# An attention and mixture-of-experts kernel: first matmul of each job of row maxima issued once, with register loads, weight loads, routing work and two f32 matmuls changed beside it

## The chip, the cores and the metric

The kernel runs on one core of a Trainium2 chip. The metric is the device time of one execution in microseconds (us). A profile of one execution gives the time of every instruction on the engines: TensorE (PE in the tables; PEld is its loading of weights), VectorE (DVE), ScalarE (ACT), GpSimd (POOL) and SyncE (SP, which issues transfers). A small "q" behind an engine's name (DVEq, SPq) marks what its sequencer does: register loads, address arithmetic, issuing of transfers.

## The reference

Four sequences of 1024 tokens with 128 features go through one transformer block:

```python
k, q, v = x @ Wk.T, x @ Wq.T, x @ Wv.T            # 16 heads of 8 features
k, q = layernorm(k, kln_g, kln_b), layernorm(q, qln_g, qln_b)   # per head
att = softmax(where(causal, -inf, (q * E**-0.25) @ (k * E**-0.25).T))
x = layernorm(x + (att @ v) @ Wo.T + bo)
logits = x @ router_w.T + expert_bias                # 160 experts
top_w, top_idx = top_k(sigmoid(logits), 8)           # weights normed, times 2.5
routed = sum over the 8 experts of top_w * (silu(x @ w_gate[e].T) @ w_down[e].T)   # 128 -> 64 -> 128
shared = silu(x @ w_gate_shared.T) @ w_down_shared.T
out = layernorm(x + routed + shared)
```

The softmax needs the maximum of each row of scores ahead of the exponentials; the router needs for every token its eight experts and, for every expert, the list of its tokens.

## The kernel before

**Three stages.** `project` (L129) makes queries, keys and values. `attend` (L843) runs 16 units, four head groups (g = 0 to 3) of four batches; each unit is 40 tiles of scores (k = 0 to 39). `finish` (L1432) turns the experts' weights, applies them to pages of tokens, and gathers the results.

**A unit of attention.** Before the exponentials of a unit, the maxima of its score rows are made one unit ahead: 38 jobs of matmuls into PSUM (`score_block`, L1281), each taken by one maximum of VectorE (`take`, L1168) out of a ring of banks. In batches 1 to 3, `score_block` issues the first matmul of each job twice (L1296 to L1298, `again`); the second, at L1299, overwrites the same columns. Then come, tile by tile, the scores again in turned form (`score_tile`, L1307), ScalarE's exponentials (L1121), POOL's causal masks on the diagonal tiles (L1079), and the matmuls with the values (`add_values`, L1320), which wait for the masks.

**Work beside the tiles.** While batch b goes through attention, batch b - 1, in two chunks of 512 tokens, is projected, normed and routed beside it. Constants `K_...` (L943 to L947) say at which tile of a unit each step is issued on each engine. In g = 0 and g = 1 each chunk gets its output projection, its norm and its scores for the experts (`Route.score`, L586: an f32 matmul with one row for the bias, L593, and one with the router's weights). In g = 2 the experts' counts are made (`plan`, L727), pages are placed (`place_experts`, L744), and the first chunk's tokens get their ranks within their experts (`Route.rank`, L606: bf16 matmuls with 0/1 matrices and an f32 one with one row for the experts' base, L617); VectorE packs (`pack`, L766), sorts (`sort_slots`, L785) and makes row numbers (`work_rows`, L795). In g = 3 the second chunk follows. POOL then scatters the tokens to their experts' pages, one indirect transfer for 128 rows (`scatter`, L547, issued at L555; 64 per batch, at the 16 tiles of `K_SCATTER`, at most one per tile), in program order with the masks. SyncE (L1023) issues in each unit the clearing of pages, stores of x1 or of the page names (`store_te`), and loads for the next units. Batch 3's own routing is done in the front of `finish`.

**The front of the finish.** SyncE loads the experts' weights in 20 loads into four buffers (`load_w`, L1560): four loads, the stores of x1, the other loads (L1612 to L1618). The buffers lie in tiles that the page steps use later (`xg`, `y`, `rows`). TensorE turns them (`turn_w`, L1879), ScalarE keeps them (`keep_w`, L1685), and the routing of batch 3 goes on beside it.

**Page steps.** There are 152 steps: 36 per batch for pages of tokens, eight pages of one expert each per step, and two per batch for the shared expert. For each step VectorE copies the weights of seven of its eight pages to a staging buffer (L1773) and ScalarE the eighth; the expert's number is a register read from the table of page names in the chip. Every fourth step one register load fetches four steps' names: 28 registers for VectorE (L1767), four for ScalarE (L1704). `NAMED` (L1513) is that four. `dve.snap` (L1771) turns a register into an address. TensorE multiplies gate (L1942) and down (L1962) with the staged weights; it turns the tokens at L1972. From the second batch's steps on, pieces of the gather and of the sum over eight experts of the batch before (`add_up`, L1785; POOL's gathers at L1651) are done beside the steps; the rest of it is the tail.

Of the kernel before, what the change touches and what calls it, by code (L numbers as in the profile page):

```python
# [11 lines left out]
P = 128  # L12
# [71 lines left out]
def build(nc, x, Wk, Wq, Wv, Wo, bo, kg, kb, qg, qb, rw, eb, wg, wd, wgs, wds, consts, out):  # L84
    ctx = ExitStack()
    with ctx:
# [23 lines left out]
        moe = Moe(sem, sb, dram)  # L110

        attn = ExitStack()
        with attn:
# [10 lines left out]
            attend(nc, sem, passed, loads, qk_stored, cst, v_all, q6, k6, o_ring, route)  # L124

        finish(nc, sem, passed, cst, sgT, sdT, o_ring, moe, route, wg, wd, out)
# [280 lines left out]
class Moe:  # L407


    def __init__(self, sem, sb, dram):  # L410
# [11 lines left out]
        self.chosen = sb("chosen", [P, P], BF16)  # L422
        self.minus = sb("minus", [P, 1])
# [23 lines left out]
        self.e = arena.take(CT * EXPERTS)  # L447
        self.key = [arena.take(CT * EXPERTS) for _ in range(2)]
# [30 lines left out]
        self.moe_consts = sem("moe_consts")  # L479

# [21 lines left out]
class Route:  # L502
# [83 lines left out]
    def score(self, pe, c, h):  # L586
# [19 lines left out]
    def rank(self, pe, c, h):  # L606
        s, m = self.s, self.m
        pe.wait_ge(m.base_ready, 3 * (c // CPB) + 3)
        s.wait_free(pe, ("k", c, h))
        for a in range(2):  # L610
# [6 lines left out]
            done = self.nc.tensor.matmul(to, self.cst[0:1, C_ONE:C_ONE + P], m.base[0:1, :], start=False, stop=True)  # L617
# [109 lines left out]
    def plan(self, dve, b):  # L727
# [3 lines left out]
        if b:  # L731
            dve.wait_ge(m.base_ready, 3 * b)
# [11 lines left out]
    def place_experts(self, dve, b):  # L744
        m = self.m
        dve.wait_ge(m.base_ready, 3 * b + 1)
# [3 lines left out]
        dve.wait_ge(m.base_ready, 3 * b + 2)  # L750
        self.nc.vector.tensor_scalar(m.base[:, :], m.base[:, :], float(PAGE << UPPER), float(FIRST << UPPER), ALU.mult, ALU.add
                                     ).then_inc(m.base_ready, 1)

    def name_pages(self, dve, b):
        m = self.m
        dve.wait_ge(m.mask_ready, CPB * (b + 1))
        dve.wait_ge(m.slots_sorted, 4 * b + (1 if b < BATCH - 1 else 3))
# [8 lines left out]
    def pack(self, dve, c, n):  # L766
# [6 lines left out]
        if n == 0:  # L773
            dve.wait_ge(m.mask_ready, CPB * (c // CPB + 1))
            if c % CPB and c < CHUNKS - CPB:
                dve.wait_ge(m.te_ready, 3 * (c // CPB) + 2)
# [66 lines left out]
def attend(nc, sem, passed, loads, qk_stored, cst, v_all, q6, k6, o_ring, route):  # L843
# [4 lines left out]
    with ctx:  # L848
# [38 lines left out]
        masked = sem("masked")  # L887
        prob_used = sem("prob_used")
# [56 lines left out]
        K_COUNT, K_PLACE, K_NAME = 2, 5, 25  # L945
        K_RANK, K_PACK, K_SORT, K_ROWS = {2: (9, 12), 3: (3, 6)}, {2: (14, 18), 3: (8, 12)}, {2: (16, 20), 3: (10, 14)}, {2: 22, 3: 16}
        K_SCATTER = (0, 1, 4, 12, 13, 16, 17, 24, 26, 27, 29, 30, 32, 33, 35, 36)  # L947

        def chunk_beside(b, g):
            return CPB * (b - 1) + g % 2 if b else None  # L950

        def s_beside(b, g, k):
            c = chunk_beside(b, g)
            if c is None:
                return []
# [1065 lines left out]
```

## Time and profile before

| | before |
|---|---|
| median of 2 runs | 1390.12 us (1386.88 to 1393.36) |
| the profiled execution | 1384.3 us |
| its span in the trace | 1382.6 us |
| granted clock, mean | 0.842 |
| attention, batch 0 to batch 3 | to 762.6 us |
| front of the finish | 762.6 to 846.5 us |
| page steps | 847 to 1284 us |
| the rest of the gather | to the end |

The span is what lies between the first and the last instruction; the execution's own time is 1.7 us more. In a table of stretches, PEclk 1.00 is TensorE's full clock of 2.4 GHz and 0.50 is 1.2 GHz. In lists of instructions, square brackets give how long the engine had idled before and what ended that.

### The profile page before, as it was taken

How to read it: one execution, taken by the hardware profiler on the slowest of the kernel's cores; microseconds unless marked ns; L12 is line 12 of the kernel's file. 1: busy time of each engine (PE TensorE's matmuls, PEld its weight loads, DVE VectorE, ACT ScalarE, POOL GpSimd, SP SyncE). 2: the span in 40 equal slices, each digit the busy share in tenths (PEclk: the TensorE clock that was granted, in tenths of full speed). 3: DMA queues.
4: the chain of work that ended last, by engine and by line, in shares of the span. 5: the costliest groups of instructions: out<-in, count | busy, mean ns of one | idle time of the engine just before them, and what ended most of it. 6: DMA issues, size and time to landing. Idle time of an engine off the chain costs nothing. (4 is left out here: it accounts for less than half of the span.)

```text
span 1382.6 us, 31476 instructions
## 1 busy us (share of the span) xinstructions
PE 1062.8 (77%) x11008; PEld 607.9 (44%) x11008; DVE 841.4 (61%) x2623; ACT 700.2 (51%) x1486; POOL 664.9 (48%) x735
## 2 busy tenths in 40 slices
PE   6619999999999999999987697787777777767100
PEld 3304334444444444444432475565555555555100
DVE  1759888875777758778731252555665665656333
ACT  4620767654556545556464356666555555555100
POOL 5000122210256545556455577714746747575775
PEclk9965899997899979999977669899788788898555
DMA  3681143320234313342221667777667666676321
GB/s 125 225 269 43 53 158 122 120 96 10 102 130 150 119 34 124 127 144 106 96 104 36 171 172 228 256 236 246 213 218 238 196 215 215 218 227 206 109 59 54
DMA packets 152821, 206.26 MB, mean 149 GB/s; under 512 B 44790, under 2 KB 76252, under 8 KB 152668
## 3 DMA queue, kind: packets, MB, share of 16 engines
q1 hardware_dynamic: 134876, 166.50, 36.9%
q0 software_dynamic: 17792, 37.78, 9.1%
q8 instruction: 88, 1.44, 0.4%
q14 instruction: 65, 0.53, 0.1%
HBM read 89.64 MB, written 114.30 MB: 148 GB/s over the span
## 5 line engine op out<-in xcount | busy, mean ns | idle before, releaser
L1174 DVE TENSOR_REDUCE top<-ps_top 128x1 f32<-128x512 f32 (+1 forms) x512 | 307.5, 649 | 96.2 <-PE ps_top L1299 51.2
L1121 ACT ACTIVATE prob<-ps_s 128x512 f32<-128x512 f32 (+1 forms) x512 | 265.4, 575 | 158.2 <-PE ps_s L1316 102.2
L1651 POOL DMA_INDIRECT rows<-expert_out,idx x256 | 268.4, 1049 | 135.1 <-issue 75.8
L1773 DVE TENSOR_SCALAR late<-w_all 128x192 f32 x1008 | 197.6, 266 | 178.9 <-issue 142.6
L555 POOL DMA_INDIRECT expert_in<-x_ring,idx x256 | 254.0, 992 | 83.3 <-issue 68.8
L1299 PE MATMUL ps_top<-k,q 56*128 56x512 bf16 (+3 forms) x768 | 233.4, 356 | 29.5 <-DVE causal L1260 28.1
L1316 PE MATMUL ps_s<-q,k 56*128 56x512 bf16 (+3 forms) x768 | 207.9, 346 | 6.7 <-ACT prob L1121 2.9
L1942 PE MATMUL bank<-late 128*64 128x64 f32 x2304 | 115.9, 253 | 98.0 <-DVE late L1773 93.9
L1079 POOL TENSOR_SCALAR_AFFINE_SELECT prob<-prob 128x512 f32<-128x512 f32 x128 | 81.9, 648 | 216.1 <-ACT prob L1121 127.5
L1332 PE MATMUL ps_o<-prob,v_now 128*32 128x512 f32 (+3 forms) x1536 | 177.6, 537 | 3.4 <-ACT prob L1121 1.8
L1942 PEld LDWEIGHTS bank<-late 128*64 128x64 f32 x2304 | 95.2, 160 | 128.8 <-issue 116.9
L1297 PE MATMUL ps_top<-k,q 56*128 56x512 bf16 (+3 forms) x399 | 128.0, 369 | 10.2 <-DVE top L1174 8.0
L1316 PEld LDWEIGHTS ps_s<-q,k 56*128 56x128 bf16 x768 | 57.4, 95 | 155.3 <-issue 60.8
L1972 PE MATMUL bank<-cst,xg 128*128 128x128 f32 x608 | 115.4, 320 | 12.5 <-DMA xg<-expert_in 9.6
L1962 PE MATMUL ps_d<-late 64*64 64x128 f32 x2304 | 115.0, 320 | 0.0
L1302 PE MATMUL ps_top<-causal,pick 64*128 64x128 bf16 x512 | 111.2, 236 | 0.0
L1749 ACT ACTIVATE late<-bank 128x256 f32<-128x256 f32 x152 | 58.9, 388 | 101.1 <-PE bank L1942 99.2
L1755 ACT COPY y<-ps_d 128x512 f32<-128x512 f32 x144 | 84.4, 587 | 46.1 <-PE ps_d L1962 44.8
L1299 PEld LDWEIGHTS ps_top<-k,q 56*128 56x128 bf16 x768 | 71.5, 99 | 65.7 <-DVE causal L1260 29.0
L1744 ACT COPY late<-bank 128x512 f32<-128x512 f32 x152 | 89.6, 590 | 17.2 <-PE bank L1972 17.0
L1303 PE MATMUL ps_top<-causal,pick 64*128 64x64 bf16 x512 | 98.1, 202 | 0.0
L1972 PEld LDWEIGHTS bank<-cst,xg 128*128 128x128 f32 x608 | 74.3, 158 | 45.3 <-issue 30.2
(214 smaller groups left out, 1379.3 us busy)
## 6 DMA issues: line engine op xcount, KB each, us to landing
expert_in<-zeros SPq DMA_DIRECT2D x16, 2304.0 KB, 10.5
xg<-expert_in SPq DMA_DIRECT2D x144, 256.0 KB
expert_out<-y SPq DMA_DIRECT2D x144, 256.0 KB
q<-q_split SPq DMA_DIRECT2D x32, 224.0 KB
k<-k_split SPq DMA_DIRECT2D x32, 224.0 KB
expert_in<-x_ring,idx POOLq DMA_INDIRECT x256, 2.3
rows<-expert_out,idx POOLq DMA_INDIRECT x256
q_split<-part SPq DMA_DIRECT2D x8, 384.0 KB, 2.6
```

Source lines behind the costliest of these rows:

```text
L555: pool.indirect_dma_start(m.xs[c // CPB], bass.IndirectOffsetOnAxis(ap=m.idx[:, t, k:k + 1], axis=0), m.x1_ring[:, c % (2 * CPB), t % CT, ...
L1121: act.activation(prob[:, slot + heads[0], 0:n], bank[:, 0:n], ACT.Exp).then_inc(prob_ready, 1)
L1174: nc.vector.reduce_max(top[:, heads[0], cols[0]:cols[0] + 1], scored, AX.X).then_inc(top_taken, 1)
L1297: nc.tensor.matmul(bank[:, end - w:end], q6[g][half, h // 2, i * P:(i + 1) * P], k6[g][half, h // 2, j0:j0 + w], start=True, stop=True)
L1299: done = nc.tensor.matmul(bank[:, end - w:end], q6[g][half, h // 2, i * P:(i + 1) * P], k6[g][half, h // 2, j0:j0 + w], start=True, stop=n ...
L1316: done = nc.tensor.matmul(bank[:, at * n:(at + 1) * n], k6[g][half, h // 2, j * P:(j + 1) * P], q6[g][half, h // 2, (c + 1) * CH - n:(c + ...
L1332: done = nc.tensor.matmul(ps_o[VPAD * h:VPAD * (h + 1), CH - n:CH], v_now[g % 2][:, j, VW * h:VW * h + VPAD], prob[:, (GH * m + h) % PROBS ...
L1651: pool.indirect_dma_start(rows[t % 3][:, k, :], None, m.ys[t // KT], bass.IndirectOffsetOnAxis(ap=m.idx[:, t, k:k + 1], axis=0)).then_inc( ...
L1773: done = nc.vector.tensor_scalar(w_st[n % WST][:, q, :], of[:, bass.ds(e, 1), :].rearrange("p o w -> p (o w)"), 1.0, None, ALU.mult)
L1942: done = nc.tensor.matmul(ps_h[n % 2][a // 2 * INTER:(a // 2 + 1) * INTER, cols], w_st[n % WST][:, CT * h + a, GATE_AT[a // 2]:GATE_AT[a / ...
L1962: done = nc.tensor.matmul(ps_d[n % 2][h * PAGE:(h + 1) * PAGE, a // 2, cols], hT[n % 2][rows_, tokens], w_st[n % WST][rows_, CT * h + a, D ...
L1972: done = nc.tensor.transpose(ps_xT[n % 2][:, a * P:(a + 1) * P], xg[n % XG][:, a, :], cst[:, C_ID:C_ID + P])
```

## The change

Five things are changed.

1. Register loads of page names: VectorE loads the eight registers of one step at every step, ScalarE one register at every step.
2. Weights' loads: buffers and loads move to a class `Weights`; SyncE issues loads 0 and 1 in unit g = 0 of attention's batch 3, loads 2 and 3 in g = 1. In the finish it issues loads 4 and 5, the two stores of x1, and the rest.
3. Placing: ranks, packing, sorting and row numbers of both chunks are in g = 2; the page names are stored in g = 3. Scatters may be issued at 22 tiles of a unit: 14 per batch in g = 2, 22 in g = 3, 22 in the next g = 0, six in g = 1. Attention issues 164 of them.
4. bf16: the bias is split into three bf16 rows, which lie 32 rows apart in a table of 96, and added by one bf16 matmul with ones; the base is split into two bf16 rows. VectorE makes the splits: at the start of attention, and with two more operations in `place_experts`.
5. `score_block` issues each first matmul once.

The diff, cut to its core:

```diff
@@ attend: score_block @@
-            def score_block(b, g, u, n, again=False):
+            def score_block(b, g, u, n):
...
-                        if again and end == w:
-                            nc.tensor.matmul(bank[:, end - w:end], q6[g][half, h // 2, i * P:(i + 1) * P],
-                                             k6[g][half, h // 2, j0:j0 + w], start=True, stop=True)
...
-                            score_block(b2, g2, u2, n, b > 0)
+                            score_block(b2, g2, u2, n)
@@ Route.score, Route.rank @@
-            self.nc.tensor.matmul(to, self.cst[0:1, C_ONE:C_ONE + P], self.eb_row[0:1, :], start=True, stop=False)
+            self.nc.tensor.matmul(to, m.plain[0:96, :], m.bias[:, :], start=True, stop=False)
...
-            done = self.nc.tensor.matmul(to, self.cst[0:1, C_ONE:C_ONE + P], m.base[0:1, :], start=False, stop=True)
+            for n in range(2):
+                done = self.nc.tensor.matmul(to, m.plain[0:1, :], m.base_parts[n][0:1, :], start=False, stop=n == 1)
@@ place_experts @@
+        dve.wait_ge(m.base_ready, 5 * b + 3)
+        self.nc.vector.tensor_copy(m.base_parts[0][:, :], m.base[:, :]).then_inc(m.base_ready, 1)
+        dve.wait_ge(m.base_ready, 5 * b + 4)
+        self.nc.vector.tensor_tensor(m.base_parts[1][:, :], m.base[:, :], m.base_parts[0][:, :], ALU.subtract).then_inc(m.base_ready, 1)
@@ attend: tiles at which steps are issued @@
-        K_COUNT, K_PLACE, K_NAME = 2, 5, 25
-        K_RANK, K_PACK, K_SORT, K_ROWS = {2: (9, 12), 3: (3, 6)}, {2: (14, 18), 3: (8, 12)}, {2: (16, 20), 3: (10, 14)}, {2: 22, 3: 16}
-        K_SCATTER = (0, 1, 4, 12, 13, 16, 17, 24, 26, 27, 29, 30, 32, 33, 35, 36)
+        K_COUNT, K_PLACE, K_NAME = 2, 5, 30
+        K_RANK = {8: (0, 0), 10: (0, 1), 17: (1, 0), 19: (1, 1)}
+        K_PACK, K_SORT = {12: (0, 0), 14: (0, 1), 21: (1, 0), 24: (1, 1)}, {13: (0, 0), 15: (0, 1), 22: (1, 0), 25: (1, 1)}
+        K_ROWS = {16: 0, 27: 1}
+        K_SCATTER = (0, 1, 4, 5, 12, 13, 16, 17, *range(24, 38))
@@ attend: SyncE, batch @@
+                    elif g < GROUPS - 1:
+                        for n in range(weights.BUFS)[2 * g:2 * g + 2]:
+                            weights.load(sp, n)
@@ attend: VectorE, ahead of the first row maxima @@
+            nc.vector.tensor_copy(m_.plain[:, :], cst[:, C_ONE:C_ONE + P]).then_inc(m_.moe_consts, 1)
+            nc.vector.memset(m_.bias[:, :], 0.0).then_inc(bias_made, 1)
+            for n in range(3):
+                whole = route.eb_row[:, :] if n == 0 else rest[n - 1]
+                dve.wait_ge(bias_made, 3 * n + 1)
+                nc.vector.tensor_copy(part, whole).then_inc(bias_made, 1)
+                dve.wait_ge(bias_made, 3 * n + 2)
+                nc.vector.tensor_copy(m_.bias[32 * n:32 * n + 1, :], part[32 * n:32 * n + 1, :]).then_inc(bias_made, 1)
+                if n < 2:
+                    nc.vector.tensor_tensor(rest[n], whole, part, ALU.subtract).then_inc(bias_made, 1)
+                    dve.wait_ge(bias_made, 3 * n + 4)
@@ finish: SyncE @@
-            for n in range(WN):
-                load_w(n)
+            for n in range(weights.BUFS, weights.BUFS + 2):
+                weights.load(sp, n)
             for c in C:
                 route.store_x1(sp, c)
-            for n in range(WN, W_LOADS):
-                load_w(n)
+            for n in range(weights.BUFS + 2, W_LOADS):
+                weights.load(sp, n)
@@ finish: ScalarE, stage @@
-                if i % NAMED == 0:
-                    act.reg_load(experts_of, te_row[b].rearrange("o (n q) -> o n q", q=PAGES)[:, i:i + NAMED, PAGES - 1])
+                act.reg_load(expert_of, te_row[b][0:1, PAGES * i + DVE_PAGES:PAGES * (i + 1)])
@@ finish: VectorE, stage @@
-                if i % NAMED == 0:
-                    dve.reg_load(experts_of, te_row[b].rearrange("o (n q) -> o n q", q=PAGES)[:, i:i + NAMED, 0:DVE_PAGES])
+                dve.reg_load(experts_of, te_row[b][0:1, PAGES * i:PAGES * (i + 1)])
```

## Rows read from the trace of the kernel before

**Rows 1.** Stretches: us, busy us (xcount) by engine, PEclk, DMA share, GB/s.

```profile
168.00:197.50 29.50, 28.25 (x280) 12.11 (x280) 24.37 (x46) 20.83 (x44) 5.43 (x9) 1.00 0.33 113
258.80:298.90 40.10, 38.92 (x344) 18.90 (x342) 30.72 (x73) 23.48 (x48) 8.04 (x13) 1.00 0.28 97
299.00:347.50 48.50, 47.32 (x344) 22.19 (x342) 30.91 (x73) 23.77 (x48) 6.69 (x12) 0.79 0.22 75
347.60:390.30 42.70, 40.43 (x342) 18.38 (x340) 32.31 (x75) 23.03 (x46) 14.48 (x19) 0.88 0.29 99
390.40:430.00 39.60, 38.60 (x350) 18.25 (x348) 28.46 (x63) 22.84 (x46) 22.61 (x27) 0.96 0.35 118
430.00:597.50 167.50, 159.93 (x1376) 75.65 (x1372) 123.34 (x284) 92.95 (x188) 91.57 (x107) 0.94 0.33 113
597.50:755.10 157.60, 144.26 (x1122) 62.76 (x1116) 90.64 (x225) 91.01 (x187) 91.73 (x106) 0.90 0.29 102
762.60:846.50 83.90, 64.41 (x374) 50.92 (x374) 29.44 (x105) 41.90 (x97) 57.91 (x59) 0.76 0.72 187
```

**Rows 2.** TensorE in time: start, duration, operation; a repeated first matmul.

```profile
290.10 0.39 PE L1297 MATMUL ps_top<-k,q 56*128 56x512 bf16 x1
290.32 0.38 PE L1299 MATMUL ps_top<-k,q 56*128 56x512 bf16 x1
```

**Rows 3.** A stretch at low clock; and, in time, the matmul ahead of another.

```profile
320.80:341.20 20.40, 20.40 (x117) 9.90 (x118) 9.97 (x26) 6.91 (x13) 0.64 (x1) 0.50 0.01 2
...
684.00 0.39 PE L1297 MATMUL ps_top<-k,q 56*128 56x512 bf16 x1 [1.39 <-DVE top L1174]
```

**Rows 4.** Groups, shapes apart: xcount | busy us, mean ns | idle before.

```profile
L1297 PE MATMUL ps_top<-k,q 56*128 56x512 bf16 x255 | 84.5, 394 | 5.3 <-DVE top L1174 4.2
...
L1297 PE MATMUL ps_top<-k,q 56*128 56x384 bf16 x84 | 29.3, 362 | 2.7 <-DVE top L1174 1.8 <-DVE top L1176 0.8
```

**Rows 5.** TensorE in order of time, ranks in a unit of batch 3.

```profile
721.09 0.53 PE L617 MATMUL ps_s<-base,cst 1*128 1x160 f32 x2
721.56 0.24 PE L613 MATMUL ps_s<-late,chosen 128*128 128x160 bf16 x1
721.64 0.23 PE L614 MATMUL ps_s<-late,before 128*128 128x160 bf16 x1
```

**Rows 6.** VectorE: the group of packing; in time, set-up of attention.

```profile
L782 DVE SCALAR_TENSOR_TENSOR late<-late 128x640 uint32<-128x640 uint32 x8 | 6.5, 818 | 9.0 <-ACT late L648 9.0
...
102.60 0.22 DVE L1263 TENSOR_SCALAR chosen<-cst 128x128 bf16<-128x128 f32 x1
```

**Rows 7.** GpSimd at attention's end, TensorE's turns of weights, in time.

```profile
752.88 0.95 POOL L555 DMA_INDIRECT expert_in<-x_ring,idx  x1 [0.30 <-issue]
753.85 1.28 POOL L537 TENSOR_TENSOR late<-late,bo_row 128x512 f32<-128x512 f32 x1
...
767.70 0.69 PE L1885 MATMUL bank<-cst,rows 128*128 128x128 f32 x2 [13.81 <-DMA rows<-L_ffn_w_down]
...
788.59 0.69 PE L1885 MATMUL bank<-cst,rows 128*128 128x128 f32 x2 [4.20 <-DMA rows<-L_ffn_w_down]
```

**Rows 8.** Page steps, L1773 alone: us, DVE busy (xcount), PEclk, DMA, GB/s.

```profile
849.00:939.90 90.90, 49.48 (x252) 0.90 0.74 239
939.90:1281.30 341.40, 148.02 (x756) 0.83 0.68 219
```

**Rows 9.** Register loads: xcount, ns minimum/median/maximum, first to last start.

```profile
L1767 DVEq TENSOR_LOAD <-o_ring x36: 4393/5116/7002, 845.0 to 1269.3; - x36
...
L1704 ACTq TENSOR_LOAD <-o_ring x36: 887/990/1759, 849.5 to 1271.4; - x36
```

**Rows 10.** TensorE's groups of the page steps: busy us, mean ns, idle before.

```profile
L1942 PE MATMUL bank<-late 128*64 128x64 f32 x2304 | 115.9, 253 | 98.0 <-DVE late L1773 93.9
...
L1972 PE MATMUL bank<-cst,xg 128*128 128x128 f32 x608 | 115.4, 320 | 12.5 <-DMA xg<-expert_in 9.6
...
L1962 PE MATMUL ps_d<-late 64*64 64x128 f32 x2304 | 115.0, 320 | 0.0
```

More of the change, by code:

```diff
@@ L109, in build @@
         o_ring = sb("o_ring", [P, 2, KT, P])
-        moe = Moe(sem, sb, dram)
+        moe = Moe(sem, sb, dram, cst)
+        weights = Weights(sem, sb, wg, wd)
         attn = ExitStack()
@@ L447, in __init__ @@
         self.e = arena.take(CT * EXPERTS)
+        self.base_parts = [self.e[:, n * EXPERTS // 2:(n + 1) * EXPERTS // 2].bitcast(BF16) for n in range(2)]
         self.key = [arena.take(CT * EXPERTS) for _ in range(2)]
@@ L479, in __init__, with load, wait @@
         self.moe_consts = sem("moe_consts")
+class Weights:
+    TURNED = 4
+    STEPS = EXPERTS // TURNED
+    LOADED = 2 * TURNED
+    LOADS = EXPERTS // LOADED
+    BUFS = 4
+    def __init__(self, sem, sb, wg, wd):
+        self.wg, self.wd = wg, wd
+        self.xg, self.y, self.rows = sb("xg", [P, 4 * CH]), sb("y", [P, 3 * CH]), sb("rows", [P, 3 * TOPK * P])
+        size = CT * P + (self.LOADED + 1) * INTER
+        parts = [self.rows[:, 0:size], self.rows[:, size:2 * size], self.xg[:, 0:size], self.y[:, 0:size]]
+        self.g_nat = [one[:, 0:CT * P].rearrange("p (n h) -> p n h", h=P) for one in parts]
+        self.d_nat = [one[:, CT * P:] for one in parts]
+        self.loaded = [sem(f"wn_loaded{n}") for n in range(self.BUFS)]
+        self.turned = sem("weights_turned")
+    def load(self, sp, n):
+        k, first = n % self.BUFS, max(n * self.LOADED - 1, 0)
+        if n >= self.BUFS:
+            sp.wait_ge(self.turned, 2 * (n - self.BUFS) + 2)
+        sp.dma_start(self.g_nat[k], self.wg.rearrange("e i h -> (e i) h")[n * self.LOADED * INTER:(n + 1) * self.LOADED * INTER, :]
+                     .rearrange("(n p) h -> p n h", p=P)).then_inc(self.loaded[k], 16)
+        if n == 0:
+            sp.dma_start(self.d_nat[0][:, 0:INTER], self.wd[0]).then_inc(self.loaded[0], 16)
+        sp.dma_start(self.d_nat[k].rearrange("p (e i) -> p e i", i=INTER)[:, first - n * self.LOADED + 1:, :],
+                     self.wd[first:(n + 1) * self.LOADED, :, :].rearrange("e h i -> h e i")).then_inc(self.loaded[k], 16)
+    def wait(self, pe, n):
+        k = n // 2 % self.BUFS
+        pe.wait_ge(self.loaded[k], 32 * (n // 2 // self.BUFS + 1) + (16 if k == 0 else 0))
 class Ring:
@@ L986, in attend @@
                 for k in K_SCATTER:
-                    ready = CT * TOPK * (CPB * (b - 1) + (0 if g < 2 else 1 if g == 2 or k <= K_ROWS[3] + 1 else 2))
-                    if g == 2 and k <= K_ROWS[2] + 1:
-                        ready -= CT * TOPK
-                    if n < ready:
+                    chunks = CPB if g == 3 else sum(k > rows_at[c] + 1 for c in range(CPB)) if g == 2 else 0
+                    if n < CT * TOPK * (CPB * (b - 1) + chunks):
                         scatter_at[b, g, k] = n
@@ L1429, in start, with finish @@
                 sp.dma_start(dst[HALF * e:HALF * e + HROWS, :, :], rows[:, GH * g + e:GH * (g + 1):2, bass.ds(b * SEQ, SEQ)]).then_inc(self.done[g], 16)
-def finish(nc, sem, passed, cst, sgT, sdT, o_ring, m, route, wg, wd, out):
+def finish(nc, sem, passed, cst, sgT, sdT, o_ring, m, route, weights, out):
     ctx = ExitStack()
@@ L1485, in finish @@
         ps_xT, ps_h = banks[0:2], banks[2:4]
-        wn_loaded = [sem(f"wn_loaded{s}") for s in range(WN)]
-        w_turned = sem("weights_turned")
+        w_turned = weights.turned
         w_kept2 = sem("weights_kept")
@@ L1682, in _ @@
         def _(act):
-            experts_of = [act.alloc_register(f"late_expert{n}") for n in range(NAMED)]
+            expert_of = act.alloc_register("late_expert")
             def keep_w(n):
@@ L1759, in _ @@
         def _(dve):
-            experts_of = [dve.alloc_register(f"expert{n}_{q}") for n in range(NAMED) for q in range(DVE_PAGES)]
+            experts_of = [dve.alloc_register(f"expert{q}") for q in range(PAGES)]
             def stage(n):
@@ L1879, in turn_w @@
             def turn_w(n):
-                k, part = n // 2 % WN, n % 2
-                pe.wait_ge(wn_loaded[k], 32 * (n // 2 // WN + 1) + (16 if k == 0 else 0))
+                k, part = n // 2 % weights.BUFS, n % 2
+                weights.wait(pe, n)
                 if n >= 2:
```

99 lines of the change are left out of this document (41 added, 58 removed).

## The prediction

> **What bounds the kernel now.** I read first the table of stretches [rows 1], cut at the borders of attention units, and ask of each unit which engine is full. The unit of batch 0, which issues no matmul twice, is full on TensorE (PE, 28.25 of 29.50 us). So are the units of batch 1, group by group: 38.92 of 40.10, 47.32 of 48.50, 40.43 of 42.70, 38.60 of 39.60. VectorE (DVE) has 30.72, 30.91, 32.31 and 28.46 us of work in them; it is the next engine. Batches 2 and 3 repeat the pattern, and in batch 3 GpSimd (POOL) works until the end. The second thing to see there is the granted clock: 1.00 in some units, 0.79 or 0.88 in others. The row of one low stretch [rows 3] shows 20.40 us at 0.50, that is at 1.2 of 2.4 GHz, with PE always busy; the matmul at 684.00, two us ahead of another such stretch, began after 1.39 us of idling behind VectorE's row maxima. I take what such low stretches return from this: PE does in one us there about 0.55 of what it does in one us at 2.4 GHz.
>
> Next the page steps, read by the seven copies of each (L1773) and by their register loads (L1767). A step is 2.53 us in the first stretch (90.90 us, 252 copies, 36 steps) and 3.16 us in the second, where pieces of the tail are done beside it (341.40 us, 756 copies, 108 page steps, with the shared expert's own steps in that time) [rows 8]. One load of 28 registers has a median of 5.116 us [rows 9], 1.28 us per step: VectorE's sequencer can issue no copy meanwhile, and the matmuls that need the copies waited 93.9 us for them [rows 10]. Steps are thus set by VectorE's queue: load plus about 1.2 us of issuing, and about 1.65 us with pieces.
>
> **The first matmuls, once.** Each of the 12 units of batches 1 to 3 has 38 jobs (399 duplicates in all, as the last unit looks ahead to none). A duplicate of 512 columns holds PE from 290.10 to 290.32, 0.22 us [rows 2]; with 384 columns I take three quarters, 0.165, and for the 60 smaller ones at most 0.11: 255 x 0.22 + 84 x 0.165 + 5.4 = 75 us, 7.2 per unit [rows 4]. Of PE's work all of it goes; of the time less, since VectorE becomes the next bound.
>
> **bf16 matmuls.** A one-row f32 matmul of 160 columns takes 0.47 us (721.09 to 721.56), a bf16 one 0.08 (721.56 to 721.64) [rows 5]. Four biases become one bf16 matmul each: 1.6 us less in each g = 0 and g = 1 unit. In each chunk's ranks four become two times two bf16: 1.25 less a chunk. VectorE gets two small operations per batch (0.5 us), and ahead of attention ten dependent ones at 0.2 to 0.4 us, going by the 0.22 us copy there [rows 6]: +3 us, since the first unit's row maxima fill VectorE behind them; at least 0, at most 4.
>
> **Placing.** Both chunks' packing, sorting and row numbers now lie in g = 2. A pack operation is 0.82 us [rows 6] and a chunk's whole sequence about 5.1, by my estimate: g = 2 has 32.3 + 5.1 + 0.5 = 38 us of VectorE, against 29 of PE (40.4 busy, less what the low clock added, less 7.2, plus the ranks that move in). It becomes VectorE's unit, about 39 to 40 us; g = 3 loses what g = 2 gains and is left with 26 us on PE. The scatters per batch go to g = 2 (14), g = 3 (22), the next g = 0 (22) and g = 1 (6). They follow each other at 0.95 + 0.30 of issue, about 1.26 us [rows 7], so 14 in a row hold POOL 18 us, and the causal masks queue behind them; behind each mask wait the value matmuls. In batch 2 that costs me 4 us. In batch 3 POOL has 36 scatters in g = 2 and 3 (45 us), eight masks and two additions of 1.28 us: some 53 us from its first scatter to its end, against 40 + 20 of the engines before it; POOL ends this batch as it does now.
>
> **Attention's sum.** At full clock the units would take 34 (PE 31.3, VectorE 30.7), 34, 40, 30. PE will now idle between jobs. The front of the finish, where PE idles too (64.41 of 83.90 us busy), shows a granted clock of 0.76 [rows 1], the page steps 0.83 to 0.90 [rows 8]; so I take 0.80 for all units, 40% of the time low, where one us is worth 0.82: 38, 38, 40, 32 = 148 for batch 1 (now 171.2), 152 for batch 2 (now 167.5) and 152 for batch 3 (now 157.6, POOL's tail). 452 against 496: **45 us less**, bounds 20 and 85.
>
> **Weights' loads.** The front of the finish now idles until 767.70 for its first load, 5 us after attention's drain, and 4.20 us once more at 788.59 [rows 7]. Both waits go, since four loads of 20 then lie in the chip; the later loads come 1 to 4 us earlier. SyncE issues the early ones behind the stores of x1 in g = 0 and 1 of batch 3, ahead only of transfers not needed before the next unit. With the cheaper biases (4.5) and ranks (4) that is 18 us, part of it covered by ScalarE, which paces the turning of weights: I take **14 less**, bounds 6 and 18. Ten scatters fewer are POOL's, which is not last there.
>
> **Names.** VectorE loads 8 registers at every step instead of 28 at every fourth. No such load is in the trace. The rows give 183 ns a register for 28 and 248 for 4 [rows 9]; the line through both medians is 0.30 us plus 0.172 a register, so 8 cost 1.68 us where a step's share was 1.28: +0.39 in the steps without pieces; with pieces 1.68 + 1.65 = 3.33 against 3.08 to 3.16, +0.25 by the first of the two. 36 x 0.39 + 108 x 0.25 = **41 us more**. From above: twice the four-register load, 1.98 us, +84. From below: if eight adjacent words came as one (28 came as four runs of seven, 4 as four single words), 0.30 + 0.17 = 0.47 us; PE, with 346 us of work in 152 steps, 2.28 each [rows 10], would then set the step, and at most the 93.9 us of its wait are to be had. I take the line, as 8 lies between 4 and 28. ScalarE's load of one register (0.47 by the same line, 0.25 now) is off the path: VectorE releases the step later.
>
> The Trainium skill, "DMA: Bandwidth & Descriptors", section "Latency and other measured facts", gives a register load from memory a floor of about 600 ns and says that the compiler unrolls four times to spread it, which speaks against this part; three more floors in four steps would be 0.45 us a step, by estimate +60 us in place of +41. The rows' own fixed part, 0.30 us, is half of it.
>
> **Sum.** 1384.3 (profiled execution; span 1382.6) + 3 - 45 - 14 + 41 = 1369; the median of the runs stands 6 us above the profiled one: **1375 us**. The gather of the tail and batch 0 are not touched.
>
> **Rivals.**
> 1. *Cheap register loads.* If eight adjacent words cost less than eight single ones, say 1.25 us, steps are 2.45 and 2.90 us: 36 x -0.08 + 108 x -0.18 = -22 in place of +41, and the time is 1312. At 1.0 us PE's 2.28 sets the plain steps: 36 x -0.25 + 108 x -0.43 = -55, and 1279. For it: adjacency; against it: from 4 to 28 registers both rows stay near 0.2 us a register, whatever the runs. I take 1312 as its time. Chance 0.26.
> 2. *The clock (slower).* In attention PE waits for each of 38 jobs of row maxima; if it idles as at 684.00 in every unit [rows 3], the low stretches take most of a unit. A unit wholly at 0.50 needs 31.3 / 0.55 = 57 us instead of 34. At a mean clock of 0.64, 72% of the time low, a us is worth 0.68: the units take 46, 46, 43 and 38, 173 a batch; three batches less the 11 us that the last unit saves, as it looks ahead to none, are 508, +12 against now instead of -45: 1375 + 57 = 1432. The total is slower than now from about 0.74 down, where attention gains only 30. The duplicates keep PE busy just in those gaps. Against it: the unit of batch 0 runs at 1.00 without any [rows 1], though with VectorE at 24 us, not 31. Chance 0.17.
> 3. *Dear register loads.* At 1.98 us: 1375 + 43 = 1418. Chance 0.12.
> 4. *VectorE and POOL hold attention.* Masks behind scatters, and only 20 us gained: 1400. Chance 0.10.
>
> The Trainium skill, "TensorE: Matmul & The Clock Gate", section "Why this matters for your kernels", names idle gaps between bursts of matmuls as what lowers TensorE's throughput; it is the second rival's rule, and the trace agrees in so far as 684.00 shows a gap ahead of a low stretch.
>
> **Chances and range.** Forecast 0.35, with its own range of 1350 to 1400. A measurement of this kernel tells about 2% from no change, 27.8 us: faster is below 1362, slower above 1418. Faster: rival 1 nearly whole and a quarter of the forecast, 0.36, rounded up to 0.38 for the other bounds; slower: most of rival 2 and half of rival 3, 0.22; within: 0.40. The range of 1300 to 1428 leaves out the far ends of rivals 1 and 2.
>
> **What would show it.** Names: the register load's row at 1.7 us, and steps of 2.9 and 3.3 us. Duplicates: units of g = 0 near 38 us, PE idle behind VectorE's maxima, clock near 0.8. Placing: g = 2 longest, full on VectorE. Front: no wait for a load in the first 30 us. I am wrong if the load of eight is under 1.3 us, or if the granted clock of attention leaves 0.74 to 0.90.

## The result, and the profile after

The changed kernel takes 1265.14 us (median of two runs, 1260.1 to 1270.19) against 1390.12: a ratio of 0.910, with a 95% interval of 0.892 to 0.928. That is 125 us less, where 15 were forecast, and it lies below the range. Times of kernels from here on are medians without slow runs, that is runs more than 1.5% above the fastest of the same kernel; the trace of the register loads alone is of a slow one.

The profiled execution after has a span of 1258.4 us, 124.2 less than the 1382.6 before. Cut in both traces at the same events (the first and last exponential of attention, ScalarE's first and last copy of turned tokens in the page steps), the difference lies here:

| stretch | before, us | after, us | difference | forecast |
|---|---|---|---|---|
| up to attention's first exponential | 138.6 | 141.2 | +2.6 | +3 |
| attention, batch 0 | 120.2 | 120.2 | 0 | 0 |
| attention, batches 1 to 3 | 492.5 | 441.9 | -50.6 | -45 |
| front of the finish, to the first step | 96.4 | 83.4 | -13.0 | -14 |
| page steps | 433.6 | 369.7 | -63.9 | +41 |
| rest of the gather | 101.3 | 102.0 | +0.7 | 0 |

One row of this table misses, by 105 us. (The forecast cut attention at GpSimd's end, at 755.1; cut so, at 713.4 after, attention is 44 us shorter and the front 19.) The register loads are where it comes from. These are their rows after (count: minimum/median/maximum in ns, first to last start), eight registers on VectorE and one on ScalarE, against the 28 and four of [rows 9]:

```profile
L1802 DVEq TENSOR_LOAD <-o_ring x144: 593/652/2085, 784.4 to 1155.3; - x144
...
L1739 ACTq TENSOR_LOAD <-o_ring x144: 273/326/1115, 788.4 to 1155.6; - x144
```

A load of eight has a median of 0.652 us, not the 1.68 of the prediction's line, and half of the 1.28 us that a step's share of the long load was. The seven copies of the steps, as [rows 8] showed them before (stretch, its length, VectorE busy with these copies, granted clock, DMA share, GB/s), and the matmuls that need them, as in [rows 10]:

```profile
787.00:864.60 77.60, 51.21 (x245) 0.96 0.86 287
864.60:1156.40 291.80, 151.98 (x749) 0.92 0.79 255
```

```profile
L1977 PE MATMUL bank<-late 128*64 128x64 f32 x2304 | 105.8, 238 | 48.6 <-DVE late L1808 40.6 <-ACT late L1779 6.3 <-ACT late L1743 0.5
```

The 36 page steps of the first batch now take 2.10 us each, those of the others 2.53 to 2.69. TensorE waits 40.6 us for the copies where it waited 93.9, and the granted clock of these stretches rose from 0.90 and 0.83 to 0.96 and 0.92.

Attention, unit by unit in batch 1, then batches 2 and 3, then the front of the finish, to be read beside [rows 1] (stretch, length, busy us of PE, PEld, DVE, ACT, POOL with counts, granted clock, DMA share, GB/s):

```profile
261.40:297.40 36.00, 33.17 (x302) 15.32 (x300) 30.51 (x73) 22.96 (x49) 8.03 (x13) 1.00 0.31 107
297.40:333.70 36.30, 33.11 (x302) 15.31 (x300) 30.50 (x73) 22.92 (x48) 6.71 (x12) 1.00 0.29 100
333.70:375.30 41.60, 37.01 (x342) 16.34 (x340) 37.53 (x94) 23.37 (x48) 19.36 (x23) 0.92 0.32 107
375.30:405.60 30.30, 27.70 (x274) 11.87 (x272) 24.62 (x46) 20.84 (x45) 25.11 (x30) 1.00 0.48 160
405.60:558.10 152.50, 138.41 (x1215) 60.50 (x1213) 123.67 (x286) 90.61 (x189) 90.36 (x107) 0.92 0.37 124
558.10:703.30 145.20, 122.77 (x1005) 49.16 (x1002) 88.38 (x225) 88.65 (x186) 85.43 (x102) 0.91 0.38 124
703.30:786.70 83.40, 52.14 (x382) 41.96 (x382) 31.73 (x116) 41.99 (x99) 54.62 (x57) 0.86 0.63 162
```

The unit g = 1 of batch 1, 48.50 us at a clock of 0.79 before, takes 36.30 at 1.00. g = 2 is the long unit now, with VectorE at 37.53 of 41.60. So attention came out near its forecast. The experiments show that it did so for another reason than the one given.

### The profile page after: what moved, and what is told of

The parts are those of the page before. It is cut to its first block and busy times, and to the rows that moved or that the text cites. A ratio compares the mean times of both kernels' runs of the same rounds, so it can differ in the third digit from the quotient of the medians.

```text
span 1258.4 us, 30847 instructions
## 1 busy us (share of the span) xinstructions
PE 945.1 (75%) x10577; PEld 529.4 (42%) x10577; DVE 855.4 (68%) x2641; ACT 696.6 (55%) x1486; POOL 653.3 (52%) x735
## 3 DMA queue, kind: packets, MB, share of 16 engines
q1 hardware_dynamic: 134876, 166.50, 40.6%
## 5 line engine op out<-in xcount | busy, mean ns | idle before, releaser
L1687 POOL DMA_INDIRECT rows<-expert_out,idx x256 | 261.8, 1023 | 114.6 <-issue 74.8
L1360 PE MATMUL ps_top<-k,q 56*128 56x512 bf16 (+3 forms) x768 | 230.3, 358 | 45.3 <-DVEq L1330 31.2
L1808 DVE TENSOR_SCALAR late<-w_all 128x192 f32 x1008 | 206.2, 273 | 73.9 <-issue 51.4
L1977 PE MATMUL bank<-late 128*64 128x64 f32 x2304 | 105.8, 238 | 48.6 <-DVE late L1808 40.6
L2007 PE MATMUL bank<-cst,xg 128*128 128x128 f32 x608 | 106.5, 300 | 25.5 <-DMA xg<-expert_in 21.9
L1977 PEld LDWEIGHTS bank<-late 128*64 128x64 f32 x2304 | 86.7, 147 | 77.0 <-issue 59.9
L1360 PEld LDWEIGHTS ps_top<-k,q 56*128 56x128 bf16 x768 | 65.8, 96 | 94.1 <-DVE top L1223 51.4
L1997 PE MATMUL ps_d<-late 64*64 64x128 f32 x2304 | 104.7, 297 | 0.0
L1834 DVE SCALAR_TENSOR_TENSOR x_ring<-rows,w_top,x_ring 128x128 f32<-128x128 f32 x128 | 44.1, 344 | 82.3 <-DMA rows<-expert_out,idx 82.2
L2007 PEld LDWEIGHTS bank<-cst,xg 128*128 128x128 f32 x608 | 68.0, 148 | 56.0 <-DMA xg<-expert_in 30.0
```

The lines of the kernel that those rows point to most:

```text
L1360: done = nc.tensor.matmul(bank[:, end - w:end], q6[g][half, h // 2, i * P:(i + 1) * P], k6[g][half, h // 2, j0:j0 + w], start=True, stop=n ...
L1687: pool.indirect_dma_start(rows[t % 3][:, k, :], None, m.ys[t // KT], bass.IndirectOffsetOnAxis(ap=m.idx[:, t, k:k + 1], axis=0)).then_inc( ...
L1808: done = nc.vector.tensor_scalar(w_st[n % WST][:, q, :], of[:, bass.ds(e, 1), :].rearrange("p o w -> p (o w)"), 1.0, None, ALU.mult)
L1977: done = nc.tensor.matmul(ps_h[n % 2][a // 2 * INTER:(a // 2 + 1) * INTER, cols], w_st[n % WST][:, CT * h + a, GATE_AT[a // 2]:GATE_AT[a / ...
L1997: done = nc.tensor.matmul(ps_d[n % 2][h * PAGE:(h + 1) * PAGE, a // 2, cols], hT[n % 2][rows_, tokens], w_st[n % WST][rows_, CT * h + a, D ...
L2007: done = nc.tensor.transpose(ps_xT[n % 2][:, a * P:(a + 1) * P], xg[n % XG][:, a, :], cst[:, C_ID:C_ID + P])
```

## The experiments

Low-clock time is worked out below as twice (1 - granted clock) times length, over the twelve units of batches 1 to 3: 85 us before, 58 after.

### One part alone, one part undone

**The register loads alone**, in the kernel before:

```diff
-                if i % NAMED == 0:
-                    dve.reg_load(experts_of, te_row[b].rearrange("o (n q) -> o n q", q=PAGES)[:, i:i + NAMED, 0:DVE_PAGES])
+                dve.reg_load(experts_of, te_row[b][0:1, PAGES * i:PAGES * (i + 1)])
```

(and ScalarE's likewise).

> The kernel before, with the register loads of the change alone (eight registers for VectorE, one for ScalarE, at every step). Theory A (the load's price did it: eight adjacent words take 0.65 us, not the 1.68 us of my line): the page steps shrink by the 64 us that lie between the two traces, the rest stands: about 1325 us. Theory B (my price was right in this surrounding, the steps became faster through what else was changed, the clock or the transfers): loads of 1.3 us and more, steps not shorter, 1385 to 1430 us.

Measured 1322.9 us, beside 1389.3 for the kernel before: 66 us less, with the ratio between 0.940 and 0.955. Steps of 2.08 us in the first batch and 2.57 to 2.71 in the others, as after; the page steps together take 372.4 us, 61 less than before. The load's row:

```profile
L1765 DVEq TENSOR_LOAD <-o_ring x144: 593/627/2326, 860.5 to 1233.5; - x144
```

Theory A holds. The price of the load made the steps shorter, with nothing else changed.

**The 28 registers put back** into the kernel after:

> The kernel after, with the register loads of before (28 for VectorE, four for ScalarE, at every fourth step). Theory A: page steps longer by 64 us, loads of 5.1 us, about 1329 us. Theory B (steps gained through clock or transfers): under 1290 us.

Measured 1329.0 us, ratio 0.956 (0.948 to 0.964), 64 to 68 us more than after (1265.14 and, in a later session, 1260.90); steps of 2.55 and 3.03 to 3.14 us. The load's row:

```profile
L1805 DVEq TENSOR_LOAD <-o_ring x36: 4333/4980/8266, 786.7 to 1213.0; - x36
```

Theory A again, from the other side.

**The repeated matmuls alone taken out** of the kernel before (the lines with `again` deleted):

> The kernel before, with only the repeated first matmuls taken out. Theory A (TensorE set attention's units; its work is less by 75 us and VectorE takes over): attention some 40 us shorter, the granted clock in it not under 0.90, about 1350 us. Theory B (the repeats held the clock up; it is the other parts that make attention shorter): clock of attention under 0.85, attention within 10 us of before, 1380 us or more.

Measured 1398.3 us, ratio 1.008 (1.003 to 1.013): slower by 9 us. Attention's batches 1 to 3 went from 492.5 to 504.6 us, and low-clock time in them from 85 to 188. Three of its units, in the columns of the units above:

```profile
254.80:292.80 38.00, 35.16 (x307) 16.34 (x305) 30.51 (x73) 22.98 (x49) 8.03 (x13) 1.00 0.30 102
292.80:341.70 48.90, 46.42 (x307) 21.03 (x305) 30.80 (x73) 23.73 (x49) 6.73 (x12) 0.72 0.21 74
420.80:471.30 50.50, 47.53 (x307) 21.93 (x305) 31.55 (x73) 23.79 (x49) 24.20 (x29) 0.70 0.29 98
```

The first line is at full clock, as the same unit before was [rows 1]: 38.0 against 40.1 us. So 38 repeats are worth 2.1 us of the unit's time, where the prediction took out 7.2 us of TensorE and, together with the bf16 bias, some 6 of the unit's time. The other two show units at 0.72 and 0.70. Theory B, the clock, is the one that holds in this surrounding (attention is 12 us longer, 2 more than B had).

**The repeats put back** into the kernel after:

> The kernel after, with the repeated first matmuls put back. Theory A: attention 35 to 45 us longer than after, page steps as after, about 1305 us. Theory B (the repeats are hidden by VectorE in the new placing): within 10 us of after, 1265 to 1275 us.

Measured 1275.28 us, ratio 0.915 (0.909 to 0.921), 10 to 14 more than after. Batches 1 to 3 take 454.6 us; units of g = 0 and g = 1 take 38.1 to 38.9 at full clock, 2.1 more than the 36.0 after. Theory A's 35 to 45 us are not there. Theory B's 10 us are nearer, though its reason, that VectorE hides the repeats, holds in part only: 2 us a unit show.

**The bf16 matmuls alone**, in the kernel before:

```diff
-            self.nc.tensor.matmul(to, self.cst[0:1, C_ONE:C_ONE + P], self.eb_row[0:1, :], start=True, stop=False)
+            self.nc.tensor.matmul(to, m.plain[0:96, :], m.bias[:, :], start=True, stop=False)
```

(and the base in two bf16 rows, with VectorE's splits).

> The kernel before, with only the bf16 bias and base of the change (repeats stay). In before, units g = 0 and g = 1 are long (47 to 49 us) where the clock falls, and it falls just behind the four f32 matmuls of one row. Theory C (these matmuls, in which TensorE takes long over little work, let the clock fall; the bf16 form ends that): units of g = 0 and g = 1 at 38 to 39 us and a clock of 1.00, attention 25 us shorter or more, about 1355 us. Theory D (they cost only their own 1.6 us a unit; the clock falls for another reason): units of 47 us still occur, attention 10 us shorter, 1370 to 1380 us.

Measured 1342.02 us, ratio 0.963 (0.957 to 0.970), 51 us less. Batches 1 to 3 take 453.5 us, 39 less than before, and 27 us of them at low clock instead of 85. Four of its units (g = 0 and 1 of batches 1 and 2):

```profile
259.90:298.10 38.20, 37.01 (x342) 17.89 (x338) 30.96 (x73) 23.48 (x49) 8.00 (x13) 1.00 0.29 101
298.10:336.60 38.50, 36.96 (x340) 17.87 (x338) 30.73 (x73) 23.47 (x48) 6.76 (x12) 1.00 0.28 94
417.80:456.70 38.90, 37.01 (x342) 17.89 (x338) 31.45 (x73) 23.48 (x48) 24.49 (x29) 1.00 0.37 126
456.70:495.60 38.90, 37.01 (x340) 17.92 (x338) 31.48 (x73) 23.48 (x49) 22.83 (x28) 1.00 0.36 120
```

The second and the fourth answer to units of 48.6 and 47.8 us before. 2 us of that is the matmuls' own time (forecast 1.6); the rest is the clock. Theory C holds.

**The f32 bias put back** into the kernel after:

> The kernel after, with the bias alone as f32 matmul of one row again. Theory C: units of g = 0 and g = 1 with clocks of 0.7 to 0.8 and 45 to 50 us, attention longer by 30 us or more, 1295 us or more. Theory D: 1.6 us more in each of six units and some 4 in the front of the finish, about 1278 us.

Measured 1290.6 us (1284 and 1297), 25 to 30 us more than after. Units at 0.81 to 0.88 return:

```profile
299.50:344.10 44.60, 41.70 (x309) 18.61 (x305) 30.80 (x73) 23.58 (x49) 6.82 (x12) 0.81 0.23 81
417.00:459.90 42.90, 38.79 (x307) 17.01 (x304) 31.23 (x73) 23.11 (x48) 30.17 (x36) 0.88 0.37 124
613.80:659.00 45.20, 41.90 (x307) 18.78 (x305) 30.84 (x73) 23.44 (x49) 15.54 (x21) 0.81 0.38 119
```

The time lies between D's 1278 and C's 1295, nearer to C, with fewer long units than C expected. In the clock's record of batches 1 to 3, falls come within two us behind a bias matmul 2 times of 7 in the kernel before, 4 of 7 in the one with the register loads alone, once of 14 in the one without the repeats, and 2 of 11 here; with the bf16 bias of 96 rows, in the kernel after and in the ones that share it, none does there. So most falls come elsewhere, and in the front of the finish one comes at such a place in the kernel after too (at 739.8, 0.25 us behind the start of a bias matmul of 96 rows). In the kernel before it looks like this (TensorE in order of time; the same bias matmul takes 0.53 and then 0.82 us):

```profile
319.75 0.53 PE L593 MATMUL ps_s<-eb_row,cst 1*128 1x160 f32 x2
320.21 0.54 PE L594 MATMUL ps_s<-rwT,late 128*128 128x160 f32 x2
320.68 0.82 PE L593 MATMUL ps_s<-eb_row,cst 1*128 1x160 f32 x2
```

### What it is about the bias matmul

Two kernels from the one after, with six more matmuls ahead of each bias matmul, so that TensorE spends about as long there as in the f32 form (0.5 us):

```diff
+            for n in range(6):
+                self.nc.tensor.matmul(to, m.plain[0:96, :], m.bias[:, :], start=True, stop=True)
             self.nc.tensor.matmul(to, m.plain[0:96, :], m.bias[:, :], start=True, stop=False)
```

> The kernel after, with each bf16 bias matmul of 96 rows issued seven times, which takes TensorE about as long as the f32 form did. Theory C1 (only the time that goes by lets the clock fall): falls of the clock directly behind the bias, as in the kernel with the f32 bias, 1285 us or more. Theory C2 (one row of f32 is what lets it fall, not the time): no fall within 2 us behind a bias matmul; the time itself, some 1.7 us in six units and 4 in the finish, 1270 to 1282 us.

Measured 1275.92 us (1268 to 1278), ratio 0.924 (0.914 to 0.934). In batches 1 to 3 no fall comes within 20 us behind a bias. The kernel is 15 us slower than after in the same session, near the 14 that were expected for the added matmuls. C2 holds: the time that TensorE spends there is not it.

The other has `m.plain[0:1, :]` and `m.bias[0:1, :]` in the added six.

> The kernel after, with six bf16 matmuls of one row ahead of each bias matmul. Theory C3 (that only one of 128 rows works is what lets the clock fall, whatever the type): falls within 2 us behind the bias, as with the f32 bias, 1285 us or more. Theory C4 (the f32 form does it, not the one row): no such fall, 1270 to 1282 us, as the kernel with the bias of 96 rows seven times.

Measured 1303.1 us (1302 to 1303), ratio 0.945 (0.933 to 0.958): 27 us slower than with 96 rows, for the same count and type of matmul. Its units of g = 0, g = 0 and g = 1 in batches 1 and 2, and the unit of the 96-row kernel that answers to the last:

```profile
259.00:308.30 49.30, 46.69 (x326) 21.75 (x324) 30.81 (x73) 23.66 (x49) 8.02 (x13) 0.72 0.24 78
418.80:467.30 48.50, 44.33 (x326) 19.43 (x324) 31.28 (x73) 23.68 (x48) 32.78 (x39) 0.75 0.34 115
467.30:518.20 50.90, 47.76 (x328) 22.23 (x324) 31.62 (x73) 23.76 (x48) 12.74 (x18) 0.70 0.23 79
```

```profile
456.20:494.60 38.40, 34.65 (x326) 16.97 (x324) 30.55 (x73) 22.90 (x48) 15.57 (x21) 1.00 0.34 111
```

In time C3 holds, the single row costs whatever its type. In place it holds only in part: one fall comes 1.4 us behind the one-row matmuls, but the first (at 275.2) comes 1.9 us ahead of the first of them, behind a wait of 1.10 us for VectorE, and the kernel with 96 rows has that same wait and no fall there. That one-row matmuls cost the kernel time is shown; the two traces have 140 us of low clock in batches 1 to 3 against 75. By what steps the clock falls is not settled.

### What a register load costs

In the kernel after, VectorE's names are fetched in another form in each batch:

```diff
+                if b == 0:
+                    dve.reg_load(experts_of[0:DVE_PAGES], te_row[b][0:1, PAGES * i:PAGES * i + DVE_PAGES])
+                elif b == 1:
+                    at = i % 2 * PAGES
+                    if i % 2 == 0:
+                        dve.reg_load(experts_of, te_row[b][0:1, PAGES * i:PAGES * (i + 2)])
+                elif b == 2:
+                    at = i % 2 * DVE_PAGES
+                    if i % 2 == 0:
+                        dve.reg_load(experts_of[0:2 * DVE_PAGES], names[:, i:i + 2, 0:DVE_PAGES])
```

> The kernel after, in which VectorE's register loads take another form in each batch. Batch 0: seven adjacent words a step; batch 1: 16 adjacent every second step; batch 2: 14 in two runs of seven every second step; batch 3: eight words that lie eight apart into registers that nothing reads, and then the step's eight. Theory F (a load costs per run, and a run of eight little): 7 about 0.6, 16 adjacent 0.7 to 0.9, two runs 1.2, eight apart 1.9 us or more. Theory G (a load costs per word, but loads up to eight are far cheaper a word than longer ones): 7 about 0.57, 16 adjacent and 14 in two runs alike, 2.5 us or more, eight apart 0.65.

Its rows, in this order: seven adjacent, 16 adjacent, two runs of seven, and the eight of the change in batch 3 (the loads of words eight apart do not appear in the trace, so that this form stays without a price):

```profile
L1805 DVEq TENSOR_LOAD <-o_ring x36: 1027/1138/2335, 782.1 to 871.4; - x36
L1809 DVEq TENSOR_LOAD <-o_ring x18: 1092/1467/2122, 873.9 to 963.5; - x18
L1813 DVEq TENSOR_LOAD <-o_ring x18: 2007/2348/3654, 970.1 to 1069.7; - x18
L1816 DVEq TENSOR_LOAD <-o_ring x36: 593/598/1487, 1076.7 to 1169.5; - x36
```

Neither theory: seven words cost more than eight, and nearly as much as 16. The page steps follow, with ScalarE's load left as after: with VectorE's load of seven those of the first batch take 2.42 us, where they take 2.10 with the load of eight.

The second has six and one; four and three; one, and six from an odd place; and for four steps runs of two and runs of six.

> The kernel after, in which VectorE fetches a step's names in other pieces. Batch 0: six adjacent words and one; batch 1: four and three; batch 2: one, and six that begin at an odd place; batch 3: for four steps eight words in four runs of two and 24 in four runs of six. The rows so far: 593 ns for eight adjacent (minimum), 1092 for 16, but 1027 for seven and 2007 for two runs of seven. Theory M (words are read in pairs where a run is even, some 0.12 us a pair, singly where it is odd, 0.14 a word): six 0.45, four 0.35, three 0.45, six at an odd place 0.45 to 0.85, runs of two 0.6, runs of six 1.6. Theory N (only runs of eight are cheap): six 0.85, four 0.6, runs of two 1.2, runs of six 3.5.

```profile
L1804 DVEq TENSOR_LOAD <-o_ring x36: 803/822/2485, 782.5 to 877.0; - x36
L1805 DVEq TENSOR_LOAD <-o_ring x36: 312/322/721, 783.6 to 877.8; - x36
L1807 DVEq TENSOR_LOAD <-o_ring x36: 339/345/903, 879.5 to 983.7; - x36
L1808 DVEq TENSOR_LOAD <-o_ring x36: 747/926/1928, 879.9 to 984.5; - x36
L1810 DVEq TENSOR_LOAD <-o_ring x36: 309/317/715, 989.1 to 1118.0; - x36
L1811 DVEq TENSOR_LOAD <-o_ring x36: 1412/1428/2309, 989.4 to 1118.7; - x36
L1813 DVEq TENSOR_LOAD <-o_ring x9: 1909/2233/3052, 1123.5 to 1252.4; - x9
L1814 DVEq TENSOR_LOAD <-o_ring x9: 5730/6649/7389, 1125.5 to 1254.8; - x9
```

M and N fall both: runs of two get nothing (1909 ns for eight words), and four adjacent words (339) cost hardly more than one (309, 312). All the minima fit one count, made after the fact: a load takes some 0.24 to 0.34 us a read, and a read is one word, or four adjacent words where the run begins at a multiple of four in the row. Eight are 2 reads (593), 16 are 4 (1092), seven are 4 (1027), six are 3 (803), three are 3 (747), six from an odd place 6 (1412), eight in runs of two 8 (1909), 24 in runs of six from the third word 24 (5730). In this last load words five to eight of each step begin at a multiple of four and are still not one read, as 12 reads would make 0.48 us each; so the count goes by where the run begins. The loads of before fit too [rows 9]: 28 in four runs of seven are 16 reads (4393), ScalarE's four single words 4 (887). So the old load made 16 reads in four steps, the new ones make eight.

### The other parts

**The old placing** in the kernel after:

> The kernel after, with ranks, packing, sorting and scatters at the tiles of before. Theory C: units of g = 0 and g = 1 stay at 36 us and full clock; g = 2 and g = 3 are 36 us each instead of 42 and 31, batch 2's masks wait for no 14 scatters in a row: 1255 to 1275 us. Theory E (the new placing carries what attention gained): 1285 us or more.

Measured 1256.03 us, ratio 0.899 (0.892 to 0.907): the new placing gains nothing against this. C's total came, its units did not: without repeats, clocks of 0.71 to 0.80 are back in some units even with the bf16 bias (109 us at low clock in batches 1 to 3, which take 461 us, against 442 after), for instance g = 0 of batch 2:

```profile
409.00:456.10 47.10, 43.96 (x303) 19.82 (x300) 31.62 (x73) 23.75 (x48) 24.14 (x29) 0.71 0.30 105
```

Against that, the front of the finish is 73.1 us instead of 83.4.

**All but the placing, and the repeats kept** (register loads, early weights and bf16 in the kernel before):

> The kernel before with new register loads, early weights and bf16 matmuls: the repeats and the old placing stay. Theory O (the repeats hold the clock where TensorE otherwise waits): attention as in the bf16 kernel, 453 us for batches 1 to 3 against 461 us without repeats, 1245 to 1258 us. Theory P (repeats only cost, 2 us a unit): 1275 us or more.

Measured 1261.09 us, ratio 0.904 (0.897 to 0.910). Attention is 448.1 us, 14 us of it at low clock, the least of all kernels. O holds for attention (448 against 461); its total came 3 us above O's range. This kernel has neither the new placing nor the single matmul, and it is as fast as the one with both.

**Late weights** in the kernel after (all loads at the start of the finish):

> The kernel after, with the first four loads of weights issued at the start of the finish again, as in before. Theory A (the two waits for loads at the start come back): the front of the finish 9 us longer, about 1274 us. Theory J (the turning of weights is paced by ScalarE and takes the wait up): within 3 us of after.

Measured 1275.59 us, ratio 0.914 (0.908 to 0.921), 10 to 15 us more than after; the front takes 97.1 us instead of 83.4. Its first turn of weights:

```profile
731.29 0.69 PE L1917 MATMUL bank<-cst,rows 128*128 128x128 f32 x2 [21.30 <-DMA rows<-L_ffn_w_down]
```

After, that is released by the start of the stage and not by a load:

```profile
721.91 0.66 PE L1920 MATMUL bank<-cst,rows 128*128 128x128 f32 x2 [16.06 <-PEq L894]
```

Theory A.

**Scatters spread**: in the kernel after, `K_SCATTER` as before, 16 tiles of every unit.

> The kernel after, with scatters at the 16 tiles of before in every unit: per batch some 9 in g = 2 and 16 in each of the next three units, instead of 14, 22, 22 and 6; 11 more are left to the finish. Theory K (22 scatters in g = 0 hold the masks and make these units 40 us, and POOL's scatters hold the end of attention by some 8 us): units of g = 0 in batches 2 and 3 at 37 us, GpSimd's end of attention 5 us nearer to TensorE's, about 1253 us. Theory L (the scatters are hidden, what is moved to the finish comes back there): 1262 to 1275 us.

Measured 1241.8 us (1239 and 1245), with the ratio between 0.885 and 0.907. A unit g = 0 of batch 2 takes 38.2 us instead of 40.1, and GpSimd ends attention at 696.5, not 7 us behind TensorE but beside it:

```profile
408.00:446.20 38.20, 34.65 (x303) 15.86 (x300) 31.23 (x73) 22.95 (x48) 23.91 (x29) 0.96 0.37 129
```

```profile
695.21 1.28 POOL L579 TENSOR_TENSOR late<-late,bo_row 128x512 f32<-128x512 f32 x1
```

(after: the same operation at 712.10, with TensorE's last turn at 705.23). To part the two kernels both were run again on one chip:

> The kernel after once more, beside the next one on the same chip: 1260 to 1275 us.

> The kernel after with scatters at the 16 tiles of before in every unit, beside the kernel after on the same chip. Theory K: 10 to 15 us under it. Theory L (the first comparison was chance): within 5 us.

Measured 1260.90 us (ratio 0.914, 0.908 to 0.921) and 1253.2 (0.907, 0.896 to 0.919): 8 us, between L's 5 and K's 10 to 15. The first time it was 19 to 23 us, but beside a kernel after from other sessions. Both lean the same way and the intervals overlap; that spreading pays is likely and not shown.

## Why the prediction was wrong

**Names: the step that failed.** The prediction put a load of eight at 1.68 us, on a line through loads of four and 28 registers, and so made the steps 41 us longer. The load takes 0.65; the steps became 64 us shorter, 61 of them with this part alone. The line took the register for the unit of cost. Its two points were in fact 4 reads and 16, at 887 and 4393 ns of minimum, and a point for eight adjacent words was not on it. The prediction's lower bound, 0.30 + 0.17 = 0.47 us from the thought that adjacent words might come as one, was the right thought; but the rival made of it was priced at 1.25 us a load, 1312 us in all, and the range ended at 1300. Against that rival stood that "from 4 to 28 registers both rows stay near 0.2 us a register, whatever the runs"; this was the wrong reading, as the runs of seven were what made 28 words 16 reads. That PE would then set the step was right by half: 2.10 us in the first batch, against 2.28 worked out with PE's low clock in it; in the later ones 2.53 to 2.69, with 40.6 us of waiting left.

The Trainium skill, "DMA: Bandwidth & Descriptors", "Latency and other measured facts", has a floor of about 600 ns for such a load; here single words took 309 and four aligned ones 339, so that on this kernel the floor is half of that.

**Repeated matmuls: right sum, wrong reason.** Forecast were 7.2 us of TensorE's work a unit and, with the clock at 0.80, attention down by 45; it went down by 50.6 (44 by the forecast's own cut). That is luck: taking the repeats out alone cost 9 us, and putting them back into the kernel after cost only 10 to 14. At full clock a unit is 2.1 us shorter without them (38.1 to 36.0): PE's busy time, as recorded, falls by 3.8 and not by 7.2, and its idle time rises by 1.7. After, in the unit of 261.4 to 297.4, TensorE's loading waits for ScalarE's exponentials and VectorE's maxima in turn, most of these waits well under 1 us (us in all, times, longest):

```profile
PEld ps_s L1377 <- ACT prob L1170: 3.6, 7, 0.8
PEld ps_top L1360 <- DVE top L1223: 3.2, 8, 0.7
```

So "full on TensorE" in [rows 1] was the busy share of an engine whose jobs are bound to two others. That these short waits are what takes the other 5 us is argued from the rows, not shown by a run.

**The clock: the second rival's mechanism, at work on both sides.** Without the repeats alone, low-clock time rose from 85 to 188 us, as that rival had it, and attention by the 12 us that it gave (its mean clock was 0.64, the run's 0.81, so the equal number is luck); with the old placing it is 109 us without repeats and 14 with them. What the prediction did not see is that the one-row f32 matmuls held the clock down in before. It priced the bf16 form by TensorE's time (1.6 us a unit, 1.25 a chunk, 8.5 in the finish: some 26 in all); alone it gave 51 us, and between the traces 41, of which 39 in attention. The f32 bias put back into the kernel after costs less, 25 to 30, so this part's worth hangs on what stands beside it. The granted clock after, 0.93 in the mean of batches 1 to 3, is above the 0.80 taken and outside the 0.74 to 0.90 that the prediction allowed; that gain and the overrated repeats cancelled in the sum.

**Placing.** g = 2 became VectorE's unit (37.5 of 41.6 us; forecast 38 of 40) and g = 3 30.3 us (32). The masks behind scatters showed, in g = 0 rather than in g = 2: 40.1 and 40.8 us against 36.0 in batch 1. GpSimd ended the last batch, as forecast, 7 us behind TensorE. Together with the single matmul the placing gives nothing that these runs can measure (1261.09 without both, 1260.90 and 1265.14 with both).

**Weights' loads.** 14 less forecast, 13.0 between the traces, 13.7 by the kernel with late weights. The two waits were the right ones. With the old placing the loads gave 17.7 us (the front is 90.7 us with the bf16 matmuls alone, 73.0 with all but the placing) and the bf16 matmuls 5.7 (96.4 to 90.7); the new placing gives 10 back, where GpSimd's scatters end late.

**Set-up.** +3 forecast, +2.6 measured.

Summed by single parts: -66 (register loads), -51 (bf16), -13 (weights) make -130, and the whole change measured -125; the single matmul and the placing are together about nothing.

## What to carry to other kernels

Before a price is interpolated, ask what its unit is: two loads of different length here differed in runs and not only in words, and the third length fell off their line by a factor of 2.6. Where the granted clock differs between like units, change the form of one kind of matmul there and time the whole kernel; taking these one-row matmuls away gave 51 us, twice the some 26 estimated for their own time. And when a sum of five parts comes out near in one stretch, run each part alone before believing its reasons: here a forecast of -45 met -50 with the wrong part behind it.

## What the runs showed of the hardware

- A register load from the chip's memory costs about 0.24 to 0.34 us a read, and four adjacent words are one read where the run begins at a multiple of four: 339 ns for four, 593 for eight, but 1027 for seven and 1909 for eight in runs of two.
- Six bf16 matmuls of one row and 160 columns ahead of each bias cost the kernel 27 us more than six of 96 rows, at equal time on TensorE (1303.1 against 1275.92 us). The granted clocks of the six units g = 0 and g = 1 that hold them were 0.72, 1.00, 0.75, 0.70, 0.92 and 1.00, against 1.00, 0.96, 0.92, 1.00, 0.88 and 1.00.
- Matmuls whose results are thrown away can pay by the clock: with the old placing low-clock time in three batches was 14 us with them and 109 without, for 2 us a unit at full clock; in the kernel's time the two are level (1261.09 and 1256.03 us, intervals overlapping).
